# Exponential graph stages: two banks for the context, the parts of x one graph further ahead, and masks kept in DRAM by one stage and loaded by the other

### What does this kernel compute?

```python
adj_tri = jnp.triu(adj, k=1)
diag_mask = jnp.triu(adj, k=0) - adj_tri
for l in range(2):
    m_left = jnp.einsum('bsh,oh->bso', h, W_left[l])
    m_right = jnp.einsum('bsh,oh->bso', h, W_right[l])
    u_left = jnp.einsum('bih,bjh->bij', h, m_left) / temper
    u_right = jnp.einsum('bih,bjh->bij', h, m_right) / temper
    u = u_left * adj_tri + u_left * diag_mask + u_right * jnp.swapaxes(adj_tri, 1, 2)
    delta_exp_u = jnp.exp(u) * adj
    attention = delta_exp_u / (jnp.sum(delta_exp_u, axis=2, keepdims=True) + 1e-10)
    h_lin = jnp.einsum('bsh,oh->bso', h, W_lin[l]) + b_lin[l]
    ctx = jnp.matmul(attention, h_lin)
    h = relu(_layer_norm(ctx, ln_a[l], ln_b[l]))
x = _layernorm(x + h)    # after the second layer
```

### Which lines change?

In both exponential stages the context gets two banks and h one. The transposed x and its high and low parts are made a graph further ahead. The first exponential stage keeps, for each graph, both masks and the transposed adjacency side by side in one tile, and stores it in the fifth scratch tensor; the closing one loads that tile instead of the adjacency, and makes no masks and no transposed adjacency. SyncE's stores come behind its loads in a step.

```diff
-        exp_gnn(core, 2, scratch[1], None, scratch[2], gain=2, bias=5)
-        exp_gnn(core, 3, scratch[2], scratch[1], scratch[3], gain=4, bias=6)
+        exp_gnn(core, 2, scratch[1], None, scratch[2], scratch[4], gain=2, bias=5)
+        exp_gnn(core, 3, scratch[2], scratch[1], scratch[3], scratch[4], gain=4, bias=6)
...
-    bG, bH, bU, bC = core.banks[0:3], core.banks[3:5], core.banks[5:7], core.banks[7]
+    bG, bU, bH, bC = core.banks[0:3], core.banks[3:5], core.banks[5], core.banks[6:8]
...
-        adj = sb("adj", [128, U, N])
+        adj = None if closing else sb("adj", [128, U, N])
...
-        adjB = sb("adjB", [128, U, N])
-        adjT = sb("adjT", [128, 2, N])
-        mask = sb("mask", [128, 2, 2, N])
+        adjB = None if closing else sb("adjB", [128, U, N])
+        M = U if closing else 2
+        masks = sb("masks", [128, M, 3, N])
...
+        def mask(c, i):
+
+            return masks[:, c % M, i]
...
-                    if is_live(K, c - 4):
-                        sp.wait_ge(S(event), T(event, K, c - 4))
-                        sp.dma_start(tile_of(dst, K, c - 4), result[:, c % 2]).then_inc(S(f"stored{c % 2}"), 16)
                     if is_live(K, c + 4):
                         sp.wait_ge(S("xT32"), T("xT32", K, c + 4 - U))
                         sl = (c + 4) % U
                         load_blocks(sp, x[:, sl], x_src, K, c + 4, S(f"blocks{sl}"))
-                    if is_live(K, c + 3):
+                    if closing and is_live(K, c + 3):
+                        sp.wait_ge(S("ea"), T("ea", K, c + 3 - U))
+                        sl = (c + 3) % U
+                        sp.dma_start(masks[:, sl].rearrange("p a b -> p (a b)"), tile_of(kept, K, c + 3))\
+                            .then_inc(S(f"masks_loaded{sl}"), 16)
+                    if not closing and is_live(K, c + 3):
                         sp.wait_ge(S("mask_r"), T("mask_r", K, c + 3 - U))
                         sp.wait_ge(S("adjT"), T("adjT", K, c + 3 - U))
                         sl = (c + 3) % U
@@ -631,9 +637,19 @@
                         sp.wait_ge(S("y"), T("y", K, c + 1 - U))
                         sl = (c + 1) % U
                         sp.dma_start(res[:, sl], tile_of(res_src, K, c + 1)).then_inc(S(f"residual{sl}"), 16)
+                    if is_live(K, c - 4):
+                        sp.wait_ge(S(event), T(event, K, c - 4))
+                        sp.dma_start(tile_of(dst, K, c - 4), result[:, c % 2]).then_inc(S(f"stored{c % 2}"), 16)
+                    if not closing and is_live(K, c - 1):
+                        sp.wait_ge(S("mask_l"), T("mask_l", K, c - 1))
+                        sl = (c - 1) % 2
+                        sp.dma_start(tile_of(kept, K, c - 1), masks[:, sl].rearrange("p a b -> p (a b)"))\
+                            .then_inc(S(f"masks_kept{sl}"), 16)
                 steps(sp, body, 4, head=4)
                 for i in range(2):
                     sp.wait_ge(S(f"stored{i}"), T(f"stored{i}", LAST, U - 1) * 8)
+                    if not closing:
+                        sp.wait_ge(S(f"masks_kept{i}"), G // 2 * 16)
...
-                        pe.wait_ge(S("t"), T("t", K, c - 3))
+                        pe.wait_ge(S("t"), T("t", K, c - 4))
                         (eh, el), (hh, hl) = ([v[:, c % 2] for v in pair] for pair in (eTs, h))
-                        pe.matmul(bC[:, 0:D + 2], eh, hh, start=True, stop=False)
-                        pe.matmul(bC[:, 0:D], eh, hl[:, 0:D], start=False, stop=False)
-                        pe.matmul(bC[:, 0:D + 2], el, hh, start=False, stop=True).then_inc(S("ctx"), 1)
+                        pe.matmul(bC[c % 2][:, 0:D + 2], eh, hh, start=True, stop=False)
+                        pe.matmul(bC[c % 2][:, 0:D], eh, hl[:, 0:D], start=False, stop=False)
+                        pe.matmul(bC[c % 2][:, 0:D + 2], el, hh, start=False, stop=True).then_inc(S("ctx"), 1)
                     if c % 2 == 0 and is_live(K, c):
                         pair_product(K, c, 1)
                         pair_product(K, c, 2)
                     if is_live(K, c):
                         xh, xl = xT_of(c)
-                        pe.wait_ge(S("h_lo"), T("h_lo", K, c - 2))
-                        pe.matmul(bH[c % 2][:, 0:D], core.ones[:, :], core.bias[:, bias], start=True, stop=False)
+                        pe.wait_ge(S("h_lo"), T("h_lo", K, c - 1))
+                        pe.matmul(bH[:, 0:D], core.ones[:, :], core.bias[:, bias], start=True, stop=False)
                         for kt in range(KT):
-                            last = mm3(pe, bH[c % 2][:, 0:D], [xh[:, kt], xl[:, kt]], [wh[:, 2, kt], wl[:, 2, kt]],
+                            last = mm3(pe, bH[:, 0:D], [xh[:, kt], xl[:, kt]], [wh[:, 2, kt], wl[:, 2, kt]],
...
-                    if is_live(K, c + 2):
-                        act.wait_ge(S("xT32"), T("xT32", K, c + 2))
+                    if is_live(K, c + 3):
+                        act.wait_ge(S("xT32"), T("xT32", K, c + 3))
                         act.wait_ge(S("u_ps"), T("u_ps", K, c - 1))
-                        act.activation(xT_of(c + 2)[0], xT32[:, c % 2], ACT.Copy).then_inc(S("xT_hi"), 1)
+                        act.activation(xT_of(c + 3)[0], xT32[:, (c + 3) % 2], ACT.Copy).then_inc(S("xT_hi"), 1)
...
-                        act.activation(t[:, c % 2], bC[:, 0:D], ACT.Identity, bias=col(c, NQ), scale=col(c, Q))\
+                        act.activation(t[:, c % 2], bC[c % 2][:, 0:D], ACT.Identity, bias=col(c, NQ), scale=col(c, Q))\
...
-                steps(act, body, 3, head=2)
+                steps(act, body, 3, head=3)
...
-                    if is_live(K, c):
+                    if not closing and is_live(K, c):
 
                         pool.wait_ge(S(f"adjacency{c % U}"), B("adjacency", K, c, U, 16))
                         pool.wait_ge(S("w"), T("w", K, c - 2))
-                        pool.tensor_tensor(mask[:, c % 2, 1], adj[:, c % U], core.upper[:, :], ALU.mult).then_inc(S("mask_r"), 1)
+                        pool.wait_ge(S(f"masks_kept{c % 2}"), B("masks_kept", K, c - 2, 2, 16))
+                        pool.tensor_tensor(mask(c, 1), adj[:, c % U], core.upper[:, :], ALU.mult).then_inc(S("mask_r"), 1)
 
                         pool.wait_ge(S("adjT"), T("adjT", K, c))
-                        pool.tensor_tensor(mask[:, c % 2, 0], adjT[:, c % 2], core.lowtri[:, :], ALU.mult).then_inc(S("mask_l"), 1)
-                    if is_live(K, c + 2):
-                        pool.wait_ge(S("xT_hi"), T("xT_hi", K, c + 2))
-                        pool.tensor_tensor(xT_of(c + 2)[1], xT32[:, c % 2], xT_of(c + 2)[0].bitcast(fp32), ALU.subtract)\
+                        pool.tensor_tensor(mask(c, 0), mask(c, 2), core.lowtri[:, :], ALU.mult).then_inc(S("mask_l"), 1)
+                    if is_live(K, c + 3):
+                        pool.wait_ge(S("xT_hi"), T("xT_hi", K, c + 3))
+                        pool.tensor_tensor(xT_of(c + 3)[1], xT32[:, (c + 3) % 2], xT_of(c + 3)[0].bitcast(fp32), ALU.subtract)\
                             .then_inc(S("xT_lo"), 1)
                     if is_live(K, c - 1):
                         pool.wait_ge(S("eT_hi"), T("eT_hi", K, c - 1))
@@ -771,7 +788,7 @@
                         pool.tensor_tensor(tt, tt, core.gain[:, gain], ALU.mult).then_inc(S("gained"), 1)
                         pool.wait_ge(S("gained"), T("gained", K, c - 2))
                         pool.tensor_tensor(tt, tt, core.gain[:, gain + 1], ALU.add).then_inc(S("shifted"), 1)
-                steps(pool, body, 3, head=2)
+                steps(pool, body, 3, head=3)
...
-                        dve.wait_ge(S("adjT"), T("adjT", K, c - 1))
                         dve.wait_ge(S("eT_lo"), T("eT_lo", K, c - 2))
-                        dve.tensor_tensor(ea[:, :], e[:, :], adjT[:, (c - 1) % 2], ALU.mult).then_inc(S("ea"), 1)
+                        dve.tensor_tensor(ea[:, :], e[:, :], mask(c - 1, 2), ALU.mult).then_inc(S("ea"), 1)
 
                 def ctx_stats(K, c):
                     if is_live(K, c - 2):
                         dve.wait_ge(S("ctx"), T("ctx", K, c - 2))
-                        dve.bn_stats(col(c, ST, 6), bC[:, 0:D]).then_inc(S("bn"), 1)
+                        dve.bn_stats(col(c, ST, 6), bC[c % 2][:, 0:D]).then_inc(S("bn"), 1)
 
                 def ctx_moments(K, c):
                     if is_live(K, c - 2):
                         dve.wait_ge(S("bn"), T("bn", K, c - 2))
-                        dve.tensor_scalar(col(c, RS), bC[:, D:D + 1], 1e-10, None, ALU.add).then_inc(S("rsum"), 1)
+                        dve.tensor_scalar(col(c, RS), bC[c % 2][:, D:D + 1], 1e-10, None, ALU.add).then_inc(S("rsum"), 1)
                         dve.bn_aggr(col(c, AG, 2), col(c, ST, 6)).then_inc(S("agg"), 1)
 
                 def g_lo(K, c, j):
@@ -804,9 +820,12 @@
                     if is_live(K, c - 1):
 
                         dve.wait_ge(S("u_ps"), T("u_ps", K, c - 1))
```

(29 more changed lines are left out.)

### What did one profiled run look like?

The page is one execution under the profiler, slowest core; times in us unless marked ns, Lnnn a source line. Parts: engine busy times, 40 slices in busy tenths (PEclk is TensorE's granted clock), DMA queues, the critical chain, the costliest instruction groups (busy, mean ns, idle before and its releaser), DMA issues. The chain is left out here.

```text
span 3172.5 us, 77899 instructions
## 1 busy us (share of the span) xinstructions
PE 2930.0 (92%) x21504; PEld 2833.5 (89%) x21504; DVE 2421.8 (76%) x7049; ACT 1677.8 (53%) x4632; POOL 2299.8 (72%) x3234
## 2 busy tenths in 40 slices
PE   8999995999999987999995999997899998999998
PEld 8999985999999977989985888886899998999998
DVE  7999994777777764666664777776688887799998
ACT  4555555788778862333332444444444444455554
POOL 5777784888888884677674888887466667577777
PEclk9999997999999998999998999998999999999999
DMA  5333322222222214333323444442322221333332
GB/s 157 94 93 95 91 74 67 68 66 65 59 66 66 64 40 89 72 72 70 72 61 76 97 96 96 96 96 62 86 65 65 64 67 50 87 93 92 93 94 73
DMA packets 745377, 249.60 MB, mean 79 GB/s; under 512 B 603458, under 2 KB 742722, under 8 KB 745154
## 3 DMA queue, kind: packets, MB, share of 16 engines
q1 hardware_dynamic: 745284, 248.48, 32.3%
HBM read 172.79 MB, written 75.50 MB: 78 GB/s over the span
## 5 line engine op out<-in xcount | busy, mean ns | idle before, releaser
L242 PE MATMUL bank<-w_lo,xTh 128*128 128x384 f32 x2304 | 776.5, 337 | 0.0
L243 PE MATMUL bank<-w_hi,xTl 128*128 128x384 f32 x2304 | 775.8, 337 | 0.0
L241 PE MATMUL bank<-w_hi,xTh 128*128 128x384 f32 x2304 | 774.4, 336 | 0.0
L241 PE MATMUL bank<-xTh,w_hi 128*128 128x256 f32 x1728 | 503.2, 291 | 87.7 <-POOL xTl L751 85.6
L242 PE MATMUL bank<-xTl,w_hi 128*128 128x256 f32 x1728 | 491.3, 284 | 0.0
L243 PE MATMUL bank<-xTh,w_lo 128*128 128x256 f32 x1728 | 491.0, 284 | 0.0
L241 PEld LDWEIGHTS bank<-w_hi,xTh 128*128 128x128 f32 x2304 | 435.2, 189 | 0.0
L243 PEld LDWEIGHTS bank<-w_hi,xTl 128*128 128x128 f32 x2304 | 434.4, 189 | 0.0
L242 PEld LDWEIGHTS bank<-w_lo,xTh 128*128 128x128 f32 x2304 | 434.1, 188 | 0.0
L241 PEld LDWEIGHTS bank<-xTh,w_hi 128*128 128x128 f32 x1728 | 333.3, 193 | 101.6 <-issue 87.3
L407 ACT ACTIVATE t<-z,sm 128x384 f32<-128x384 f32 x192 | 136.3, 710 | 428.9 <-DVE sm L528 428.9
(11 more groups left out here) (161 smaller groups left out, 8135.6 us busy)
## 6 DMA issues: line engine op xcount, KB each, us to landing
x<-scratch SPq DMA_DIRECT2D x1024, 48.0 KB, 2.3
scratch<-o SPq DMA_DIRECT2D x192, 192.0 KB, 2.0
res<-scratch SPq DMA_DIRECT2D x192, 192.0 KB, 2.4
adj<-adj SPq DMA_DIRECT2D x384, 64.0 KB, 2.0
scratch<-y SPq DMA_DIRECT2D x128, 192.0 KB, 1.9
x<-x SPq DMA_DIRECT2D x256, 48.0 KB, 2.3
res<-x SPq DMA_DIRECT2D x64, 192.0 KB, 2.4
x<-scratch SPq DMA_DIRECT2D x64, 192.0 KB, 3.1
```

The lines of the kernel that those rows point to most:

```text
L241: pe.matmul(out, lhs[0], rhs[0], start=first, stop=False)
L242: pe.matmul(out, lhs[0], rhs[1], start=False, stop=False)
L243: return pe.matmul(out, lhs[1], rhs[0], start=False, stop=last)
```

### How fast was the old version?

| what | value |
|---|---|
| median of 3 runs | 3174.68 us (3174.07 to 3177.38) |
| the profiled execution, its time and its span | 3174.18 us, 3172.5 us |
| granted TensorE clock, mean | 0.975 |
| busy share: PE, PEld, DVE, ACT, POOL | 92%, 89%, 76%, 53%, 72% |
| packets of DMA, bytes | 745377, 249.60 MB |
| linear matmuls of pairs in the two stages, idle ahead of them | 87.7 us, of which 85.6 us behind POOL xTl L751 |

### What did the forecast say?

The prediction took TensorE to bound both exponential stages, with idle time to win. From 3174.7 us it took off 44 us in the closing stage and 13 us in the first, giving 3118 us, range 3098 to 3145 us.

### Faster or slower?

Change in run time: -0.47%.

The changed kernel takes 3159.72 us (median of 5, 3158.49 to 3164.31) against 3175.09 us before; the ratio is 0.9953, with a 95% interval of 0.9942 to 0.9964. That is 15.4 us faster, where 57 us were forecast. The profiled execution took 3164.31 us with a span of 3162.6 us, 9.9 us less than the one before. It was the slowest of the five, 4.6 us above the median, so the lengths of stages read from it can be some us too long.

What follows compares the result with a forecast made beforehand.

Steps and rivals of the forecast that it cites:

- two stalls: Closing stage: TensorE idles about 1.0 us per pair for x's low part and 0.17 us per context wait; both go.
- the engines freed of masks would let the gain stay: Closing stage: dropping two mask products, one transpose and five adjacency loads per graph frees the next-limiting engines; most gain stays.
- the 44 us: Closing stage: gain from removing both stalls, about 1.35 us per pair over 32 pairs.
- 13 us were counted: First exponential stage: gain of 0.2 us for each of 64 graphs.
- The queue's floor: First exponential stage: one more issue per graph on the queue keeps it from going much below 7.1 us per graph.
- GpSimd's, which was said to be similar: First exponential stage: GpSimd, two mask products still ahead of x's low part, has a floor similar to 7.1 us per graph.
- The single bank of h: Both exponential stages: one bank for h is read out in time behind the scores and context matmuls, by estimate.
- The other side: First stage stretches to 7.7 us per graph, GpSimd's round holds the closing stage; 3195 us; chance of slower 0.04.

### Why was the prediction wrong?

The forecast was 3118 us, with a range of 3098 to 3145 us; 3159.7 us were measured. The direction was right, the size was not.

**The main cause.** The closing stage kept its length, 477.0 us before and 476.7 us after, because VectorE's y = max(t, 0) + residual, which reads two tensors from SBUF, is now held while GpSimd writes the low part of x. Its mean went from 0.71 to 1.20 us; VectorE has low parts of the pair product g (`gl`) to write behind it in the same step, and TensorE waits for those 25 us in 300 us of the loop, where it waited 0.2 us before. With one wait added, so that GpSimd starts that instruction after y, y takes 0.59 us, the closing stage 447.9 us and the kernel 3132.4 us.

**What bounds the stages, and which waits go.** The prediction named TensorE and two stalls: 1.0 us per pair for x's low part and twice 0.17 us for the context's bank, 1.35 us in all (over 32 pairs 43 us; it wrote 44). Both are gone from the closing loop of the changed kernel. This step was right.

**The step that failed: that the engines freed of masks would let the gain stay.** The prediction counted GpSimd's lost mask products and VectorE's lost transpose as room, and so kept the whole of the 44 us. Measured were 0.3 us. GpSimd's low part of x, 1.0 us, now starts up to 0.17 us before y in both steps of a pair, and whichever starts first keeps the other waiting. In the odd step this comes from the lost mask products, which stood between GpSimd's shift of t and its low part of x. In the even step, the one that TensorE's wait hangs on, the low part of x starts as soon as ScalarE has written the high part, with masks or without. There y started 0.01 us ahead before the change and 0.07 to 0.15 us behind after it; what moved it was not tried. The trace before held the sign of it: where both started within 0.01 us, GpSimd's instruction took 1.42 us in place of 1.04 us, and where a mask product had started first, y took 0.71 or 0.80 us in place of 0.55 us.

The Trainium skill's page SBUF — State Buffer, section "Who interferes with whom", says that a VectorE instruction with two SBUF inputs contends with a GpSimd instruction that reads SBUF, that the ports the two share are locked for one of them at a time, and that the order of issue decides which of them blocks. By that rule y should end a fixed time after GpSimd's instruction does. The trace agrees: y ended 0.41 or 0.42 us after the low part of x in both steps, and 0.41 us after a mask product of 0.46 us before the change. Alone y takes 0.55 us, so 0.14 us of it fell under GpSimd's instruction.

**How much of the 44 us was there.** With y first the closing stage is 29 us shorter than before. A pair still takes 14.12 us, and TensorE waits 14 us in 300 us for gl. With the two banks and the lead but no kept masks, the stage took 475.0 us, and 465.8 us with y first, where TensorE still waited 24.6 us in 300 us for gl. So the prediction also left out that VectorE's low parts of g are the next thing TensorE waits for once the two stalls are gone; what sets that rest wasn't tried.

**Which part pays.** The prediction gave the lead (the parts of x one graph further ahead) most of the gain, and the second context bank two waits of 0.17 us a pair. With the banks put back and the lead kept, the kernel took 3177.1 us, no less than before: in the first stage the context then waits for t by up to 1.0 us, in the closing one by up to 1.2 us. A stall of 0.17 us in the trace before was not the price of the bank, only what the larger stall in front of it had left of it. So the lead needs the second bank here. Whether the bank needs the lead is open, as the lead wasn't taken away alone.

**The first stage.** 13 us were counted, from a floor of 7.1 us per graph that SyncE's queue sets with one more issue. It gave 10.1 us in the traces compared, with 7.16 us per graph, and 13.3 us in the trace of the kernel with y first, whose first stage is the same. Four tiles of masks instead of two took away VectorE's wait for a free tile but left a pair at 14.29 us; without masks kept, so with one issue fewer, a pair took 13.66 us. The queue's floor and the cause were right. GpSimd's, which was said to be similar, was not one: with the same mask products on GpSimd and one issue fewer a graph took 6.83 us.

**The single bank of h.** It was said to be read out in time. With y first and h in its single bank the closing stage took 447.9 us, so the bank wasn't what kept that stage at 477 us. With two banks for h, and one for the context, it took 475.1 us.

**The other side.** The prediction's rival had a first stage that gets longer and a closing one that stays where it is, held by GpSimd's round of sigma, t and gains. The first stage got shorter. The closing one did stay where it was, but not by that round, as one more wait in it shortened the stage by 29 us.

**Keeping the masks.** Once y goes first, the kernels with and without kept masks take 3132.4 and 3132.7 us. The exchange costs 18.4 us in the first stage (434.4 to 452.8 us) and brings 17.9 us in the closing one (465.8 to 447.9 us). As delivered, without that wait, the change is 18 us slower than banks and lead alone (3159.7 against 3141.9 us).

### What carries over to other kernels?

An instruction taken off GpSimd can also move what is behind it forward, and 0.1 us can turn a collision round: look at what each GpSimd instruction will start together with on VectorE, and compare the durations of one instruction in its two positions, since a spread of 0.55 to 0.80 us for the same shape is a collision already there. Where two engines collide, let the one go first that the bottleneck waits for; a single wait was worth more here (27 us) than the whole change (15 us). A small stall behind a large one says little on what its cure is worth.

### What did the runs show of the hardware?

A VectorE instruction with two SBUF inputs and a GpSimd one that starts up to 0.2 us earlier don't share: 128 x 384 elements took VectorE 0.55 us alone and 1.27 to 1.38 us behind GpSimd's 1.00 to 1.11 us. The other way round, with VectorE 0.01 us ahead, GpSimd took 1.42 us. In five graphs GpSimd started 0.44 us behind y, and then neither became longer (0.54 and 1.01 us). In the first stage the masking of the exponentials, 128 x 128 elements from two tensors of SBUF, took 0.37 us in one graph of a pair and 0.96 us behind the low part of x in the other.

In the closing loop of the changed kernel the granted clock fell from 2.4 to 1.2 GHz seven times, for 3.4 us each. Each time TensorE had shortly before had a gap of 2.12 us or so between two starts, as at 1981.79 us; the drop there begins 0.8 us after the restart (0.3 to 1.1 us in the seven), and the matmuls' starts move from 0.12 to 0.22 us apart. The same gap at 2042.36 and 2072.60 us was followed by no drop. The drop that follows 1981.79 us:

```profile
1984.48 0.28 PE L242 MATMUL bank<-gl,xTh 128*128 128x256 f32 x1
1984.60 0.35 PE L243 MATMUL bank<-gh,xTl 128*128 128x256 f32 x1
1984.75 0.42 PE L241 MATMUL bank<-gh,xTh 128*128 128x256 f32 x1
1984.96 0.42 PE L242 MATMUL bank<-gl,xTh 128*128 128x256 f32 x1
```

They cost little. Two pairs with a drop take 30.6 us and two without one 30.2 us, so seven drops come to an estimated 3 us. With y first the loop had none between 1800 and 2100 us.
